# A graph kernel on one core: segment sums by pairs of columns with 16 buffers, another split of rows in the attention loop, and another order at the end of each pass

### What is the reference?

```python
def _L0_gnn_ref(x, edge_row, edge_col, edge_val, W, b):      # row = src, col = dst
    gathered = edge_val[:, None] * x[edge_col]
    support = jax.ops.segment_sum(gathered, edge_row, num_segments=N)
    h = jnp.concatenate([x, support], axis=1)
    return jax.nn.relu(h @ W + b)

def _gatv2_layer(x, src, dst, Wl, Wr, att, b):               # H = 8 heads of C = 32
    xl = (x @ Wl).reshape(n, H, C)
    xr = (x @ Wr).reshape(n, H, C)
    e = jax.nn.leaky_relu(xl[src] + xr[dst], NEG_SLOPE)
    score = jnp.einsum('ehc,hc->eh', e, att)
    smax = jax.ops.segment_max(score, dst, num_segments=n)
    ex = jnp.exp(score - smax[dst])
    denom = jax.ops.segment_sum(ex, dst, num_segments=n)
    alpha = ex / jnp.maximum(denom[dst], 1e-16)
    out = jax.ops.segment_sum(alpha[:, :, None] * xl[src], dst, num_segments=n)
    return out.reshape(n, H * C) + b

x = _layernorm(x + _L0_gnn_ref(x, src, dst, edge_weight, W, b))
y = x                                                        # self loops are added to the edges
for Wl, Wr, att, b in two_layers:
    y = y + gelu(_gatv2_layer(y, src, dst, Wl, Wr, att, b))
out = _layernorm(x + y)
```

### Which lines change?

The segment sums are made in visits of two columns (257 KB), 220 of them, with 16 buffers for the rows and 4 for the matrices. The loop is written out. VectorE makes the matrices of even visits in one instruction, and those of odd visits come from GpSimd (difference) and ScalarE (Abs, then Relu of one minus it). The add follows three visits behind. In the attention passes, the source rows of columns 2 and 3 are added by VectorE in even groups and by TensorE in odd groups, where before VectorE added column 3 and TensorE column 2 in every group. At the end of a pass the last eight groups are weighed wholly by GpSimd, one group is summed in each step, and the transposes of the last chunk stand elsewhere in TensorE's order. Tables of visit numbers are made longer to fit (not shown).

```diff
-VS = EB // G + NJ
+VS = EB // 2 + NJ
...
-            U = gath[:, 0:4 * G * UW].rearrange("p (s g w) -> p s g w", s=4, g=G)
-            LS = ctx.enter_context(nc.sbuf_tensor("src_local", [P, 2, G], FP32))
+            DEEP, LOADED = 16, 8
+            U = gath[:, 0:DEEP * 2 * UW].rearrange("p (s g w) -> p s g w", s=DEEP, g=2)
+            HOT = OH[:, :, :, :].rearrange("p s (b g) n -> p (s b) g n", g=2)
             sums = [ps(f"sums{k}", [P, 512]) for k in range(4)]
-            rows_in = [sem(f"rows_in{k}") for k in range(4)]
-            loc_ready, hot_ready, sum_ready, added = sem("loc_ready"), sem("hot_ready"), sem("sum_ready"), sem("added")
-            turns = VS // 4
-            sup_rows = sup_d[:, :].rearrange("(m p g) w -> m p g w", g=G, p=P)
+            rows_in = [sem(f"rows_in{k}") for k in range(DEEP)]
+            LS = ctx.enter_context(nc.sbuf_tensor("src_local", [P, 4, 2], FP32))
+            FAR = work[:, 0:4 * P].rearrange("p (s g n) -> p s g n", s=2, g=2)
+            even_hot, odd_hot, loc_ready, far_ready, sum_ready, added = (
+                sem("even_hot"), sem("odd_hot"), sem("loc_ready"), sem("far_ready"), sem("sum_ready"), sem("added"))
+
+            def visited(eng, v):
+                n = min(LOADED, VS - v)
+                return nc.values_load_multi_w_load_instructions(JROW[0:1, v:v + n], (eng.engine,), min_val=0, max_val=NJ,
+                                                                skip_runtime_bounds_check_because="a count of tile boundaries, of which there are most")[1]
+
+            sup_rows = sup_d[:, :].rearrange("(m p g) w -> m p g w", g=2, p=P)
             with nc.Block() as block:
...
                 @block.sync
                 def _(sp):
-                    def one(v, s, turn, past):
-                        j = sp.value_load(JROW[0:1, bass.ds(v, 1)], min_val=0, max_val=NJ)
-                        m = group_of(v - j, EB // G - 1)
-                        if past == 4:
-                            sp.wait_ge(sum_ready, v - 3)
+                    for v in range(VS):
+                        s = v % DEEP
+                        if v % LOADED == 0:
+                            tiles = visited(sp, v)
+                        m = group_of(v - tiles[v % LOADED], EB // 2 - 1)
+                        if v >= DEEP:
+                            sp.wait_ge(sum_ready, v - DEEP + 1)
                         sp.dma_start(U[:, s], sup_rows[bass.ds(m, 1)].rearrange("a p g w -> (a p) g w")).then_inc(rows_in[s], 16)
-                    visits(sp, one)
+
+                @block.gpsimd
+                def _(pool):
+                    def local(v):
+                        s = v % DEEP
+                        pool.wait_ge(rows_in[s], 16 * (v // DEEP + 1))
+                        if v >= 8:
+                            pool.wait_ge(far_ready, v // 2 - 3)
+                        pool.tensor_tensor(LS[:, v // 2 % 4, :], FIRST[:, v:v + 1].broadcast_to([P, 2]), U[:, s, :, D], ALU.subtract).then_inc(loc_ready, 1)
+
+                    for v in range(1, VS, 2):
+                        local(v)
+
+                @block.scalar
+                def _(act):
+                    def distance(v):
+                        act.wait_ge(loc_ready, v // 2 + 1)
+                        if v >= 4:
+                            act.wait_ge(odd_hot, v // 2 - 1)
+                        for g in range(2):
+                            ins = act.activation(FAR[:, v // 2 % 2, g, :], iota_row[:, :], ACT.Abs, bias=LS[:, v // 2 % 4, g:g + 1])
+                        ins.then_inc(far_ready, 1)
+
+                    distance(1)
+                    for v in range(1, VS, 2):
+                        if v + 2 < VS:
+                            distance(v + 2)
+                        act.wait_ge(far_ready, v // 2 + 1)
+                        if v >= 4:
+                            act.wait_ge(sum_ready, v - 3)
+                        act.activation(HOT[:, v % 4], FAR[:, v // 2 % 2], ACT.Relu, bias=ones[:, 0:1], scale=-1.0).then_inc(odd_hot, 1)
 
                 @block.vector
                 def _(dve):
-                    def hots(v, s, turn, past):
-                        dve.wait_ge(rows_in[s], 16 * (turn + 1))
-                        if past >= 2:
-                            dve.wait_ge(sum_ready, v - 1)
-                        dve.tensor_tensor(LS[:, s % 2, :], U[:, s, :, D], FIRST[:, bass.ds(v, 1)].broadcast_to([P, G]), ALU.subtract).then_inc(loc_ready, 1)
-                        dve.wait_ge(loc_ready, v + 1)
-                        dve.tensor_tensor(OH[:, s % 2], iota_row[:, :].unsqueeze(1).broadcast_to([P, G, P]),
-                                          LS[:, s % 2, :].unsqueeze(2).broadcast_to([P, G, P]), ALU.is_equal).then_inc(hot_ready, 1)
-
-                    def add(v, s, past):
-                        j = dve.value_load(JROW[0:1, bass.ds(v, 1)], min_val=0, max_val=NJ)
+                    now = []
+
+                    def hots(v):
+                        s = v % DEEP
+                        dve.wait_ge(rows_in[s], 16 * (v // DEEP + 1))
+                        if v >= 4:
+                            dve.wait_ge(sum_ready, v - 3)
+                        dve.scalar_tensor_tensor(HOT[:, v % 4], iota_row[:, :].unsqueeze(1).broadcast_to([P, 2, P]), FIRST[:, v:v + 1],
+                                                 U[:, s, :, D:UW].broadcast_to([P, 2, P]), ALU.add, ALU.is_equal).then_inc(even_hot, 1)
+
+                    def add(v):
+                        if v % LOADED == 0:
+                            now[:] = visited(dve, v)
+                        j = now[v % LOADED]
                         dve.wait_ge(sum_ready, v + 1)
-                        if past:
+                        if v:
                             dve.wait_ge(added, v)
-                        dve.tensor_tensor(SUP[:, bass.ds(j, 1), :], SUP[:, bass.ds(j, 1), :], sums[s][:, 0:D].unsqueeze(1), ALU.add).then_inc(added, 1)
-
-                    def one(v, s, turn, past):
-                        hots(v, s, turn, past)
-                        if past >= 2:
-                            add(v - 2, (s - 2) % 4, past - 2)
-                    visits(dve, one)
-                    for v in (VS - 2, VS - 1):
-                        add(v, v % 4, 3)
+                        dve.tensor_tensor(SUP[:, bass.ds(j, 1), :], SUP[:, bass.ds(j, 1), :], sums[v % 4][:, 0:D].unsqueeze(1), ALU.add).then_inc(added, 1)
+
+                    for v in range(VS):
+                        if v % 2 == 0:
+                            hots(v)
+                        if v >= 3:
+                            add(v - 3)
+                    for v in range(VS - 3, VS):
+                        add(v)
 
                 @block.tensor
                 def _(pe):
-                    def one(v, s, turn, past):
-                        pe.wait_ge(hot_ready, v + 1)
-                        if past == 4:
+                    for v in range(VS):
+                        pe.wait_ge(odd_hot if v % 2 else even_hot, v // 2 + 1)
+                        if v >= 4:
                             pe.wait_ge(added, v - 3)
-                        for g in range(G):
-                            ins = pe.matmul(sums[s][:, 0:D], OH[:, s % 2, g, :], U[:, s, g, 0:D], start=(g == 0), stop=(g == G - 1))
+                        for g in range(2):
+                            ins = pe.matmul(sums[v % 4][:, 0:D], HOT[:, v % 4, g, :], U[:, v % DEEP, g, 0:D], start=(g == 0), stop=(g == 1))
                         ins.then_inc(sum_ready, 1)
-                    visits(pe, one)
...
                 def sums_at(t):
 
-                    late = NG - LAG
-                    if t < NG:
-                        return range(t - LAG, t - LAG + 1) if t >= LAG else range(0)
-                    return range(min(NG, late + 2 * (t - NG)), min(NG, late + 2 * (t - NG) + 2))
-                STEPS = NG + LAG // 2 + 1
+                    return range(t - LAG, t - LAG + 1) if LAG <= t < NG + LAG else range(0)
+                STEPS = NG + LAG + 1
...
+                def apart(q):
+
+                    return q % 2 == 0
...
                             weigh(pool, a, 0, 2, slots(a, 0, 2)[:, :, D:XW]).then_inc(by_pool, 1)
+                            weigh(pool, a, 2, G, slots(a, 2, G)[:, :, D:XW]).then_inc(late_by_pool, 1)
...
-                            pe.matmul(expd[q % 2][:, 0, :].rearrange("p (g n) -> p g n", g=2), ident[:, :], slots(q, 0, 2)[:, :, 0:D],
-                                      start=True, stop=False)
-                            pe.matmul(expd[q % 2][:, 1, 0:D], ident[:, :], slots(q, 2, 3)[:, 0, 0:D], start=True, stop=False)
+                            for k in range(1 if apart(q) else 2):
+                                pe.matmul(expd[q % 2][:, k, :].rearrange("p (g n) -> p g n", g=2), ident[:, :], slots(q, 2 * k, 2 * k + 2)[:, :, 0:D],
+                                          start=True, stop=False)
```

(105 more changed lines are left out.)

6 lines of the change are left out of this document (3 added, 3 removed).

### Where does the old version spend its time?

How to read it: one execution, slowest core, us unless ns; L and a number is a source line. 1 busy time by engine, 2 the same in 40 slices (tenths; PEclk the granted TensorE clock), 3 DMA queues, 4 the chain that set the end, 5 groups by cost and what they waited for, 6 DMA issues and landing times. The chain is left out here.

```text
span 2435.2 us, 38029 instructions
## 1 busy us (share of the span) xinstructions
PE 1901.7 (78%) x8650; PEld 1361.5 (56%) x8650; DVE 1752.1 (72%) x3972; ACT 1347.5 (55%) x5197; POOL 1466.3 (60%) x1630
## 2 busy tenths in 40 slices
PE   4655566665569998689999999976789999999976
PEld 4443444444357775356666666653456666666654
DVE  8544333333346668589999999978489999999976
ACT  2255545555400004358777878744368788778733
POOL 3277777777700005777777677726777776767712
PEclk9777878778789999899999999998899999999987
DMA  3297676775668883355555555540355555555542
GB/s 105 65 193 173 172 163 170 177 168 167 145 206 267 269 266 112 94 158 158 154 149 166 149 151 152 147 99 30 89 158 157 158 154 151 150 154 151 142 106 83
DMA packets 225447, 370.18 MB, mean 152 GB/s; under 512 B 40453, under 2 KB 168711, under 8 KB 225256
## 3 DMA queue, kind: packets, MB, share of 16 engines
q1 hardware_dynamic: 157169, 192.55, 30.1%
q0 software_dynamic: 64512, 171.82, 25.8%
q10 hardware_dynamic: 3574, 3.66, 0.5%
HBM read 272.85 MB, written 101.50 MB: 154 GB/s over the span
## 5 line engine op out<-in xcount | busy, mean ns | idle before, releaser
L1166 POOL DMA_INDIRECT gath<-gather_table,SRCI x880 | 835.7, 950 | 321.3 <-issue 260.6
L1387 ACT ACTIVATE gath<-gath 128x32 f32<-128x32 f32 x3264 | 710.8, 306 | 0.0
L1218 PE MATMUL p_sums<-gath,OH 128*128 128x272 f32 x1760 | 474.2, 410 | 99.9 <-DVE gath L1113 60.9
L768 POOL DMA_INDIRECT rows_by_src<-gath,node x440 | 433.9, 986 | 139.6 <-issue 116.7
L702 PE MATMUL p_expd<-node,HOTS 128*128 x880 | 295.3, 496 | 228.9 <-DVE HOTS L661 220.8
L1218 PEld LDWEIGHTS p_sums<-gath,OH 128*128 128x128 f32 x1760 | 318.7, 193 | 213.9 <-issue 139.0
L702 PEld LDWEIGHTS p_expd<-node,HOTS 128*128 128x128 f32 x880 | 208.5, 248 | 304.7 <-issue 268.9
L1188 PE MATMUL p_expd<-node,LBC 128*128 x2640 | 328.9, 275 | 0.0
L1188 PEld LDWEIGHTS p_expd<-node,LBC 128*128 128x128 bf16 x2640 | 260.9, 99 | 60.3 <-issue 1.9
L1260 DVE TENSOR_REDUCE scores<-work 128x32 f32<-128x1056 f32 x220 | 274.6, 1248 | 5.7
L1182 PE MATMUL p_expd<-gath,ident 128*128 128x512 f32 x440 | 236.7, 620 | 42.8 <-DMA gath<-gather_table,SRCI 40.9
(11 more groups left out here) (291 smaller groups left out, 2767.3 us busy)
## 6 DMA issues: line engine op xcount, KB each, us to landing
gath<-rows_by_src SPq DMA_DIRECT2D x122, 514.0 KB
LBC<-hots_by_node SPq DMA_DIRECT2D x220, 128.0 KB
HOTS<-hots_by_edge SPq DMA_DIRECT2D x220, 128.0 KB, 2.6
LBC<-local_rows SPq DMA_DIRECT2D x110, 128.0 KB
hots_by_node<-gath SPq DMA_DIRECT2D x110, 128.0 KB, 5.7
hots_by_edge<-gath SPq DMA_DIRECT2D x110, 128.0 KB, 4.2
gath<-gather_table,SRCI POOLq DMA_INDIRECT x880, 3.0
rows_by_src<-gath,node POOLq DMA_INDIRECT x440, 4.9
```

The source lines that it names most:

```text
L768: pool.indirect_dma_start(sup_d[:, :], bass.IndirectOffsetOnAxis(POSI[:, i:i + 1], 0), U[:, q % 4, g, :], None, bounds_check=EP - 1, oob_i ...
L1166: pool.indirect_dma_start(ROWS[:, i % (RING * G), 0:XW], None, tab_d[:, :], bass.IndirectOffsetOnAxis(SRCI[:, i:i + 1], 0)).then_inc(gathe ...
L1218: ins = pe.matmul(sums[k][:, 0:RW], OH[:, a % 2, g, :], slots(a, g, g + 1)[:, 0, :], start=(g % 2 == 0), stop=(g % 2 == 1))
L1387: ins = act.activation(R[:, h * C:(h + 1) * C], R[:, h * C:(h + 1) * C], ACT.Copy, scale=R[:, D + h:D + h + 1])
```

### How long did it take before?

| what | before |
|---|---|
| median of 3 runs | 2442.35 us |
| lowest and highest | 2435.42 and 2443.87 us |
| the profiled execution's own time | 2437.04 us |
| span of the profile | 2435.2 us |
| TensorE matmul busy | 1901.7 us (78%) |
| VectorE busy | 1752.1 us (72%) |
| GpSimd busy | 1466.3 us (60%) |
| ScalarE busy | 1347.5 us (55%) |
| matmul of the segment sums, line 839 | 976 instructions, 229.7 us |
| weighing on VectorE, line 1113 | 216 instructions, 146.7 us |

### What happened to the run time?

Faster: a run takes 2.6% less time than it did.

| | before | changed |
|---|---|---|
| median | 2438.89 us (4 runs, 2434.12 to 2443.87) | 2378.93 us (4 runs, 2374.74 to 2381.58) |
| ratio to before, 95% interval | 1 | 0.9744 (0.9724 to 0.9764) |
| span of the profile | 2435.2 us | 2379.8 us |

A forecast was written before the change was run, and what follows sets the result against it. It took TensorE, with DMA just behind, to bound the sums, and VectorE, with TensorE close behind, the attention passes: 2442 - 27 - 24 - 4 = 2387 us; predicted 2388 us, 8 times in 10 between 2358 and 2420.

The forecast's parts named there:

- the sums: Segment sums: fewer matrix instructions, 16 buffers hiding part of the waits, fewer bytes; stage from about 242 to 215 us, -27 us.
- the passes: Attention passes: VectorE saves 0.22 us in each of 220 groups, 48 us, of which half is counted: -24 us.
- the ends: End of each pass: eight VectorE instructions fewer, last chunk's chain earlier, GpSimd's work doubled; about -2 us each, -4 in all.
- The half: Attention passes: of VectorE's 48 us, -24 us counted, as TensorE's columns stay the same with heavy and light groups in turn.
- The way to the other side: Sums at 210 GB/s take 269 us (+27), heavy groups cancel VectorE's saving, tails 5 us longer: 2479 us; chance slower 0.03.

### Why was the prediction right, with one term too small and one too large?

The kernel went from 2439 to 2379 us, 60 us less; I had forecast 55 us less, 2388 us, with 2358 to 2420 as the range. That the total came so near is in part luck: the sums were forecast 16 us too small, the passes 6 us too large and the ends 3 us too small, and the three parts, which give 68 us one by one, give 60 together.

**Main cause: the segment sums, 43 us when changed alone, where the whole change gives 60.** With the new stage alone in the kernel before, the time fell by a ratio of 0.9824 (0.9801 to 0.9846), and the stage went from 241.5 to 195.4 us. I had forecast 27 us less, a stage of 215 us. The mechanism was right: TensorE was the limit, with gaps that came from VectorE waiting for rows from HBM, and there was less to multiply. The term was sized too small in two places. I took the measured 270 GB/s as what the transfers can do, which made 209 us the least for 56.5 MB. (The transfers are counted in KB of 1024 bytes and the rate is not: the bytes are 57.9 MB, which at 270 GB/s are 214 us. The changed stage took 194.8 us.) The rate was what 4 buffers let them do: with 8 buffers of the old size and a loop body of twice as many visits, the same stage ran at 304 GB/s and took 213.4 us, 28 us less. And I counted 0.235 us for a matrix instruction, busy time divided by instructions. Back to back they overlap, and 50 us hold 233 of them, 0.215 us each; beside a stop one counts with its whole 0.38 us. Buffers took 28 us, and 96 instructions fewer the remaining 19 (20.6 us by an estimate at 0.215 us each).

**The attention passes: 18 us where I forecast 24.** VectorE saves 0.21 us in each of 220 groups, 45 us. I had called VectorE the limit, and counted half, on the ground that TensorE stands close behind. With this part alone the ratio was 0.9928, 18 us (12 to 23). The half was a guess in the right direction. The row of VectorE (95% busy) does not say that its work is the limit: when 103 us of weighing were taken from it in the changed kernel, only 17 us came out; when 110 us were taken from TensorE, 22 us; both together gave 37 us. So some 15 to 20% of what either engine saves comes out there, and 40% (27 to 51) of VectorE's saving in the change at hand; why that share is larger no run shows. That GpSimd's gathers are the limit instead was tried and fell: with one of four left out, 10 us more came out, in one run. ScalarE, whose busy time and waits for VectorE's maxima and factors fill 359 of 360 us, may be the partner, but no run tested it: what limits a pass stays open.

**The end of a pass: 7 us where I forecast 4.** Alone it gave a ratio of 0.9971 (0.9959 to 0.9984). GpSimd's doubled work did not eat the gain. One tail of two stayed as it was (29.2 and 28.8 us): in the first pass VectorE prepares the next layer's weights ahead of an add for which TensorE waits 3.66 us. The other fell from 30.8 to 25.0 us, at a granted clock of 0.72 before and 0.86 after, so that a part of it can be the clock. The trace of the kernel with this part alone does not place the 7 us.

**The way to the other side did not come.** I had named slower transfers of half the size (210 GB/s). They ran at 305 GB/s, the rate of transfers of 514 KB with eight buffers. They need more of the DMA engines for it, a share of 0.94 in place of 0.86. The rate does fall to 213 GB/s when pairs have only 4 buffers and VectorE makes all matrices; the 16 buffers keep that away.

### What carries over to other kernels?

A transfer rate read beside an engine that waits now and then is what the buffers allow, not what the transfers can do: it was 270 GB/s with 4 buffers and 304 with 8. Before a floor is worked out from it, ask how many bytes are on their way. (The 304 is no ceiling either: TensorE has no gap there and asks for no more.) When a helper engine looks ahead to a later item before it hands over the present one, the buffers must cover that look-ahead: with 4 in place of 16 the stage took 676 us instead of 195, and 275 with VectorE alone, which does not look ahead. A part of the 676 us is TensorE's clock: in this stage, in which it waited 299 us for matrices, the granted clock was 0.65 in the mean, and 1.00 from 740 to 840 us in the two others. Where two engines are busy for 94 and 95% and a third for 82%, as here, do not expect what is saved on one to come out whole: it was a sixth to two fifths. Try with one engine alone before work is spread over three: VectorE alone made all matrices with no loss (2371 us against 2379).

### What did the runs show of the hardware beyond that?

VectorE's instructions with two inputs in SBUF take longer while GpSimd weighs rows. In the second tail of the changed kernel (timeline), with GpSimd at work from 2290.47 to 2298.85 us and idle again when L1362 comes the second time:

```profile
2290.47 8.38 POOL L1148 TENSOR_TENSOR gath<-gath 128x512 f32<-128x512 f32 x8 [16.46 <-ACT gath L1451]
...
2295.68 0.44 DVE L1354 TENSOR_TENSOR node<-node,p_sums 128x272 f32 x1
...
2296.86 1.00 DVE L1362 TENSOR_TENSOR node<-node,grow 128x8 f32 x1
...
2308.29 0.16 DVE L1362 TENSOR_TENSOR node<-node,grow 128x8 f32 x1
```

The product of two tensors in SBUF (L1362) took 1.00 us beside GpSimd and 0.16 us without it, and the 128x512 product of the first tail 1.58 us where the kernel before had 0.69; the add with one input in PSUM (L1354) took its usual 0.44 us beside GpSimd. With the 128x512 product moved to a time after GpSimd's last weighing it took 0.69 us again:

```profile
1571.69 4.06 POOL L1116 TENSOR_TENSOR gath<-gath 128x512 f32<-128x512 f32 x4 [3.82 <-ACT gath L1422]
...
1578.55 0.69 DVE L1340 TENSOR_TENSOR LBC<-WB,VEC 128x512 f32<-128x512 f32 x1
```

It is not so each time: a scan of 128x129 beside GpSimd took 0.43 us in the first tail of the kernel before and 0.85 in the second. The Trainium skill, GPSIMD Engine Reference, section Specifications, says that GpSimd shares its SBUF interface with VectorE, with contention for VectorE instructions that have two SBUF inputs; these traces agree, but for that one scan.

Packets of half the size cost the DMA engines more for the same rate: from 740 to 840 us, pairs moved 305 GB/s at a share of 0.94 (16,607 packets), groups of four with 8 buffers 303 GB/s at 0.86 (8,304 packets). The Trainium skill, DMA: Bandwidth & Descriptors, section Why small descriptors are slow, names a fixed cost for each packet, which fits. Its rule in the section Bandwidth, to batch transfers to 1 MiB or more for 75% of the peak, is not tested here, since no load of rows was larger than 514 KB. With 16 of them on their way, transfers of 257 KB reached the same rate as those of 514 KB with 8, but in both kernels TensorE had no gap (233 instructions in 50 us), so that its pace set the rate.
